# Two mixture-of-experts layers: computing only the chosen token-expert pairs, gathered and returned by indirect DMA

## The edit

`route`, `ExpertWeights` and `experts` are replaced by `sparse_ffn`. Tokens are turned into rows by a matmul with the identity, which gives the router logits in the same pass. Each of the two chosen pairs of a token gets a slot: the start of its expert's region plus its running rank among the tokens of that expert, a sum of matmuls with a triangle and with ones. GpSimd scatters the rows, each with its result index and its gate, into a DRAM buffer by 64 indirect DMAs of 128 rows. The routed work is then 23 tiles of 512 slots, each of one expert, whose start and expert the sync engine reads from a table that was computed on chip. A tile's rows are loaded and transposed, its expert's weights are loaded and split again (high on GpSimd, low on VectorE), the two matmul layers run, the result is transposed back, multiplied by the gates and scattered to its token's row by four indirect DMAs. In the end the two results of each token are read back, transposed and summed on TensorE and added to `x`. In the first mixture the shared expert's 8 chunks are run ahead of the tiles. Unused slots of the last tile of a region are padded with zero rows.

The diff, cut to its core:

```diff
--- before.py
+++ after.py
-def route(nc, stage, xn, w_router, identity_dram, gates_dram, guard, weights):
-    ...
-class ExpertWeights:
-    ...
-def experts(nc, stage, x, xn, gates_dram, weights, shared, widths, x_out=None):
-    ...
+REGION = N + W
+SLOT_ROW = P + 2
+TILES_MAX = 23
+SPARE = TILES_MAX - 2 * N // W
+PADS = 8 + SPARE
...
+def sparse_ffn(nc, stage, x, xn, w_router, consts, guard, shared, widths, pack_dram, bias_dram, xs_dram, y_dram,
+               scattered, y_out, x_out=None):
...
+    FIRST = CHUNKS if shared else 0
+    ITEMS = FIRST + TILES_MAX
+    ROWS_RING, W_RING, YT_RING = len(y_out), 3, 3
...
+                def load_rows(n):
+                    if n >= ROWS_RING:
+                        out_done(sp, n - ROWS_RING)
+                    at = sp.value_load(table[0:1, n:n + 1], min_val=0, max_val=E * REGION + (SPARE - 1) * W)
+                    sp.dma_start(slot_rows[:, n % ROWS_RING, :, :], xs_dram[bass.ds(at, W), :].rearrange(
+                        "(s p) r -> p s r", p=P)).then_inc(slot_in[n % ROWS_RING], 16)
...
+                sp.wait_ge(scattered, 16 * 2 * TILES)
+                for n in range(2):
+                    load_rows(n)
+                for n in range(2, TILES_MAX):
+                    load_rows(n)
+                    load_weights(n)
+                for n in range(TILES_MAX - ROWS_RING, TILES_MAX):
+                    out_done(sp, n)
+                for c in range(CHUNKS):
+                    for k in range(2):
+                        src = y_dram[k * N + c * W:k * N + (c + 1) * W, :].rearrange("(s p) d -> p s d", p=P)
+                        sp.dma_start(y_back[:, c, k, :, :], src).then_inc(y_in[c], 16)
...
+                def turn_in(q):
+                    n = q - FIRST
+                    if n == 0:
+                        pe.wait_ge(slots_ready, 2)
+                    pe.wait_ge(slot_in[n % ROWS_RING], (n // ROWS_RING + 1) * 16)
+                    if n:
+                        pe.wait_ge(x_low, q)
+                    for k in range(4):
+                        last = nc.tensor.transpose(in_ps[:, k * P:(k + 1) * P], slot_rows[:, n % ROWS_RING, k, 0:P],
+                                                   idwr[:, 0:P])
+                    last.then_inc(in_mm, 1)
...
+                def expert_up(q):
...
+                            for k, (wi, m) in enumerate(PASSES):
+                                last = nc.tensor.matmul(up_ps[0:widths[b], bank(q, b, i), :], w[:, wi, at:at + widths[b]],
+                                                        xt_part[m][:, q % 2, :], start=k == 0, stop=k == 2)
+                        last.then_inc(up_mm, 1)
...
+                def expert_down(q):
...
+                            last = nc.tensor.matmul(y_ps[:, q % 2, :], w[0:widths[b], wi, UPW + b * P:UPW + (b + 1) * P],
+                                                    hid_part[m][0:widths[b], q % 2, b, :],
+                                                    start=b == 0 and k == 0, stop=b == B - 1 and k == 2)
+                    last.then_inc(y_mm, 1)
...
+                def turn_back(q):
+                    n = q - FIRST
+                    pe.wait_ge(y_taken, q + 1)
+                    if n:
+                        pe.wait_ge(back_taken, n)
+                    for k in range(4):
+                        last = nc.tensor.transpose(back_ps[:, k * P:(k + 1) * P], y_t[:, q % 2, k * P:(k + 1) * P],
+                                                   idwr[:, 0:P])
+                    last.then_inc(back_mm, 1)
...
+                for g in range(GROUPS):
+                    if g >= 4:
+                        pe.wait_ge(rows_ready, g - 3)
+                    for t in range(3 * g, min(3 * g + 3, TILES)):
+                        last = nc.tensor.matmul(up_ps[:, g % 4, t % 3 * ROW:(t % 3 + 1) * ROW], xn[:, t * P:(t + 1) * P],
+                                                idwr[:, :], start=True, stop=True)
+                    last.then_inc(logit_mm, 1)
...
+                pe.wait_ge(chosen_ready, 1)
+                ranks = back_ps[:, 0:TILES * E].rearrange("p (t e) -> p t e", e=E)
+                nc.tensor.matmul(ranks, below[:, :], chosen[:, :, :], start=True, stop=False)
+                for back in range(1, TILES):
+                    last = nc.tensor.matmul(ranks[:, back:TILES, :], ones[:, :], chosen[:, 0:TILES - back, :],
+                                            start=False, stop=back == TILES - 1)
+                last.then_inc(rank_mm, 1)
...
+                for q in range(ITEMS):
+                    expert_up(q)
+                    if q >= 1 and q + 1 == FIRST:
+                        expert_down(q - 1)
+                    if is_tile(q + 1) and q + 1 < ITEMS:
+                        turn_in(q + 1)
+                    if q >= 1 and q + 1 != FIRST:
+                        expert_down(q - 1)
+                    if is_tile(q - 2):
+                        turn_back(q - 2)
+                expert_down(ITEMS - 1)
+                turn_back(ITEMS - 2)
+                turn_back(ITEMS - 1)
...
                 for c in range(CHUNKS):
+                    pe.wait_ge(y_in[c], 32)
...
+                        pe.wait_ge(summed, c - 3)
+                    for k in range(4):
+                        for i in range(2):
+                            last = nc.tensor.matmul(up_ps[:, c % 4, k * P:(k + 1) * P], y_back[:, c, i, k, :], idwr[:, 0:P],
+                                                    start=i == 0, stop=i == 1)
+                    last.then_inc(sum_mm, 1)
...
+                def take_x(q):
...
+                    if is_tile(q):
+                        act.wait_ge(in_mm, q - FIRST + 1)
...
+                    nc.scalar.copy(xt_part[0][:, q % 2, :], src).then_inc(x_high, 1)
...
+                for q in range(ITEMS):
+                    if q >= 2:
+                        act.wait_ge(y_mm, q - 1)
+                    if shared and is_tile(q):
+                        act.wait_ge(bias_in[(q - FIRST) % W_RING], ((q - FIRST) // W_RING + 1) * 16)
+                    if not shared and q >= 2:
+                        take_y(q - 2)
+                    for b in range(B):
+                        act.wait_ge(up_mm, q * B + b + 1)
+                        to, src = hid[0:widths[b], q % 2, b, :], up_ps[0:widths[b], bank(q, b, 0), :]
+                        if shared:
+                            nc.scalar.activation(to, src, ACT.Gelu, bias=bias_of(q)[0:widths[b], b:b + 1]).then_inc(act_ready, 1)
+                        else:
+                            nc.scalar.activation(to, src, ACT.Silu).then_inc(act_ready, 1)
...
+                pool.wait_ge(rows_copied, 1)
+                pool.wait_ge(marked, 4)
+                for k in range(2):
+                    if k:
+                        take_w_high(0)
+                    pool.wait_ge(slots_ready, k + 1)
+                    for t in range(TILES):
+                        nc.gpsimd.indirect_dma_start(
+                            xs_dram, bass.IndirectOffsetOnAxis(slot_of[:, k, t:t + 1], 0),
+                            rows[:, k, t, 0:SLOT_ROW], None).then_inc(scattered, 16)
+                for i in range(TILES_MAX + 3):
+                    if i + 1 < TILES_MAX:
+                        take_w_high(i + 1)
+                    n = i - 3
+                    if n < 0:
+                        continue
+                    pool.wait_ge(back_taken, n + 1)
+                    for k in range(4):
+                        nc.gpsimd.indirect_dma_start(
+                            y_dram, bass.IndirectOffsetOnAxis(
+                                slot_rows[:, n % ROWS_RING, k, P:P + 1].bitcast(mybir.dt.uint32), 0),
+                            y_rows[:, n % YT_RING, k, :], None).then_inc(y_out[n % ROWS_RING], 16)
...
+                nc.vector.tensor_tensor(chosen[:, :, :], pick1[:, :, :], pick2[:, :, :], ALU.add).then_inc(chosen_ready, 1)
...
+                    nc.vector.tensor_tensor(rows[:, k, :, P + 1], best[:, :], total[:, :], ALU.mult).then_inc(marked, 1)
...
+                for k, pick in enumerate((pick1, pick2)):
+                    done(nc.vector.tensor_tensor(pick[:, :, :], pick[:, :, :], rank[:, :, :], ALU.mult))
+                    done(nc.vector.tensor_reduce(goal[:, :], pick[:, :, :], AX.X, ALU.add))
+                    nc.vector.tensor_copy(slot_of[:, k, :], goal[:, :]).then_inc(slots_ready, 1)
...
+                def take_x_low(q):
+                    src = in_ps[:, :] if is_tile(q) else xn[:, q * W:(q + 1) * W]
+                    dve.wait_ge(x_high, q + 1)
+                    nc.vector.tensor_tensor(xt_part[1][:, q % 2, :], src, xt_part[0][:, q % 2, :],
+                                            ALU.subtract).then_inc(x_low, 1)
...
+                def take_low(q, b):
+                    at = (slice(0, widths[b]), q % 2, b, slice(0, W))
+                    dve.wait_ge(high_ready, q * B + b + 1)
```

(109 more changed lines are left out.)

443 lines of the change are left out of this document (216 added, 227 removed).

## The computation

```python
# first mixture (F = 512, biases, gelu, a shared expert)
shared = gelu(x @ W1s + b1s) @ W2s + b2s
rw = softmax(x @ Wr);  topw, topi = top_k(rw, 2);  topw = topw / sum(topw)
mask = sum(one_hot(topi, 8) * topw[..., None], axis=-2)
h = gelu(einsum('bsd,edf->bsef', x, W1p) + b1p)
priv = einsum('bsef,efd->bsed', h, W2p) + b2p
out = shared + einsum('bsed,bse->bsd', priv, mask)
# second mixture (H = 341, no biases)
h = silu(einsum('nc,ehc->neh', flat, w1)) * einsum('nc,ehc->neh', flat, w3)
y = einsum('neh,ech->nec', h, w2)
out = einsum('ne,nec->nc', gates, y)      # gates: top 2 of softmax, renormalised
```

## Where the time went without the edit

| | before |
|---|---|
| median of 3 runs | 2453.97 us |
| the profiled execution's own time | 2452.89 us |
| span of its trace | 2451.1 us |
| mean granted TensorE clock | 0.931 of full |
| PE busy | 2209.8 us (90%), 9168 matmuls |
| DVE busy | 1769.6 us (72%) |
| ACT busy | 1494.4 us (61%) |
| POOL busy | 199.8 us (8%) |
| DMA | 200.55 MB, 82 GB/s on average |

### Its profile

How to read it: one execution, slowest core, us unless ns; L and a number is a source line. 1 busy time by engine, 2 the same in 40 slices (tenths; PEclk the granted TensorE clock), 3 DMA queues, 4 the chain that set the end, 5 groups by cost and what they waited for, 6 DMA issues and landing times. The chain is left out here.

```text
span 2451.1 us, 26843 instructions
## 1 busy us (share of the span) xinstructions
PE 2209.8 (90%) x9168; PEld 1337.0 (55%) x9168; DVE 1769.6 (72%) x2182; ACT 1494.4 (61%) x1836; POOL 199.8 (8%) x110
## 2 busy tenths in 40 slices
PE   7999976799999963499999999999999367999999
PEld 2444433688888722255555555555555135777777
DVE  2888864677777726677789779978987236888888
ACT  2344432678888724787777778777777023555555
POOL 0000003000000002000012003001300230000000
PEclk7999986899999975799999999999999668999999
DMA  2799951312211021500222022012100213113110
GB/s 106 239 306 306 304 184 44 71 36 52 51 34 35 22 85 69 189 25 25 68 67 68 27 91 71 29 46 81 46 29 25 77 56 71 35 41 62 34 34 34
DMA packets 98490, 200.55 MB, mean 82 GB/s; under 512 B 6465, under 2 KB 56641, under 8 KB 88641
## 3 DMA queue, kind: packets, MB, share of 16 engines
q1 hardware_dynamic: 98386, 199.26, 27.1%
HBM read 165.41 MB, written 33.83 MB: 81 GB/s over the span
## 5 line engine op out<-in xcount | busy, mean ns | idle before, releaser
L1278 ACT ACTIVATE rows_masks<-rows_u,attn_big_gap 128x1024 fp8e4<-128x1024 f32 x640 | 681.6, 1139 | 140.7 <-PE rows_sel_ps L1158 134.6
L1158 PE MATMUL rows_sel_ps<-rows_masks,attn_vz 128*102 128x512 fp8e4 x2048 | 483.5, 382 | 29.3 <-DVE rows_masks L1337 29.3
L727 DVE TENSOR_TENSOR ffn_hid_low<-ffn_hid,ffn_hid_high 128x512 fp32r<-128x512 f32 (+1 forms) x480 | 333.1, 707 | 113.3 <-ACT ffn_hid_high L683 107.4
L1158 PEld LDWEIGHTS rows_sel_ps<-rows_masks,attn_vz 128*102 128x102 bf16 x2048 | 254.7, 127 | 258.7 <-issue 76.8
L1337 DVE TENSOR_TENSOR rows_masks<-rows_masks,rows_edges 128x1024 int32<-128x1024 int32 x256 | 327.8, 1280 | 17.3 <-ACT rows_masks L1278 16.9
L1322 DVE TENSOR_SCALAR rows_masks<-rows_u,attn_gap 128x1024 fp8e4<-128x1024 f32 x384 | 293.4, 792 | 13.7 <-PE rows_sel_ps L1158 10.8
L683 ACT CAST ffn_hid_high<-ffn_hid 128x512 fp32r<-128x512 f32 (+1 forms) x480 | 289.3, 620 | 16.3 <-DVE ffn_hid L759 16.3
L1164 PE MATMUL rows_pair_ps<-rows_edges,attn_vz 128*102 128x512 fp8e4 x1024 | 257.7, 379 | 0.0
L694 ACT ACTIVATE ffn_hid<-ffn_up_ps,experts_bup 128x512 f32<-128x512 f32 x288 | 199.2, 696 | 64.6 <-PE ffn_up_ps L668 64.0
L275 PE MATMUL graph_feat_ps<-graph_sim,graph_g 128*128 128x512 f32 x512 | 231.9, 596 | 5.0 <-ACT graph_sim L305 5.0
L305 ACT ACTIVATE graph_sim<-graph_sim 128x2048 f32<-128x2048 f32 x64 | 122.5, 1913 | 157.8 <-DVE graph_sim L343 157.8
(11 more groups left out here) (170 smaller groups left out, 2975.0 us busy)
## 6 DMA issues: line engine op xcount, KB each, us to landing
graph_adj<-adj SPq DMA_DIRECT2D x64, 1024.0 KB, 7.9
ffn_gates<-gates SPq DMA_DIRECT2D x16, 2048.0 KB, 14.6
edge_bytes<-graph_edges SPq DMA_DIRECT2D x64, 256.0 KB, 8.3
rows_u<-u_rows SPq DMA_DIRECT2D x32, 512.0 KB, 5.0
rows_edges<-edge_bytes SPq DMA_DIRECT2D x32, 512.0 KB, 3.6
rows_rho<-rho_rows SPq DMA_DIRECT2D x32, 204.0 KB
s_rows<-nodes_s_b SPq DMA_DIRECT2D x16, 256.0 KB, 2.7
rows_s<-s_rows SPq DMA_DIRECT2D x16, 256.0 KB, 4.0
```

The costliest lines, as they stand in the source:

```text
L727: nc.vector.tensor_tensor(hid_part[1][at], hid[at], hid_part[0][at], ALU.subtract).then_inc(low_ready, 1)
L1158: return nc.tensor.matmul(sel_ps[0:2 * PART, 2 * i + half, :], vz[:, j, h // 2, at:at + 2 * PART], masks[:, slot, j % 2, i, half * W:(half ...
L1278: last = nc.scalar.activation(masks[:, entry % RING, j, i, :], u[:, n % 2 * 2 + i, :], ACT.Sigmoid, bias=big_gap[:, 2 * e + j, h:h + 1], s ...
```

## Timing with the edit

The kernel now needs 6.6% less time.

The kernel with the change takes 2293.28 us (median; 2289.38 to 2296.72), against 2453.90 us before: a ratio of 0.9345 with a 95% interval of 0.9328 to 0.9361. It is 161 us faster; the prediction was 2295 us with a range of 2180 to 2410. The profiled execution took 2289.38 us, its span is 2287.6 us.

The account below looks back on a forecast made before the run. TensorE was taken to bound both expert stages. Scatter, tiles and drain sum to 80 + 195 + 40 = 315 against 407 and 80 + 218 + 45 = 343 against 408: 157 us less, 2297; predicted 2295 us, between 2180 and 2410.

Parts of the forecast that it names:

- Removed matmul work: Both expert stages: 1728 matmuls each become 744 (174 us) and 621 (145 us); by that alone 488 us would go.
- The price of an indirect scatter: GpSimd's 64 row scatters ahead of the first tile: 1.25 us each, taken from bounds of 0.54 and 1.26 us.
- The rival of 2.5 us a scatter: Both expert stages: scatters take 160 us, tiles 11.2 us each, 2575 us in all; chance of slower 0.11.
- routing, both stages, to the first scatter: Ahead of each expert stage: stays near its 45 us, since gate transposes leave and rank matmuls come.
- row scatter to the first tile: Ahead of the tiles: 64 scatters take 80 us a stage, under which the first stage hides its shared chunks.
- 23 tiles, first mixture: First expert stage: 8.5 us a tile with handoffs between four in-order engines, 195 us.
- 23 tiles, second mixture: Second expert stage: 9.5 us a tile with handoffs between four in-order engines, 218 us.
- drain, read-back, store: End of each expert stage: about 40 us more, entered as 40 in the first and 45 in the second.

## Looking back

### Why the prediction was right

**Removed matmul work is the cause of the gain, by the count of tiles.** The prediction said that 1728 matmuls a stage, which bound both expert stages (405 us busy of 406, 402 of 408), become 744 and 621, and that the stages then cost a tile's period times 23 and a fixed part. The second half of this is what runs show: with 31 tiles instead of 23 the kernel took 2435.5 us, 142 us more than the change's 2293.3, and 142 / 8 = 17.8 us for one tile in each mixture, near the 10.1 + 7.9 us of the trace. 23 such pairs are 414 us; the two dense stages were 814 us (406 + 408). Of the 400 us between, 236 go back: 180 between the first scatter and the first tile, 83 for the drains, the read-back and the store, and 11 elsewhere, less 38 saved in routing. The 164 us that are left are the difference of the two traces (2451.1 and 2287.6 us); the medians differ by 161. That matmuls bound the dense stages is read from the trace before; no run took matmuls out of them.

**The price of an indirect scatter was taken right, from bounds.** The prediction took 1.25 us, between 0.54 us for a load that the sync engine issues and 1.26 us for a subtraction on GpSimd; the trace has 1.27 us, 0.97 busy and 0.30 to the next. The stretch of 64 was put at 80 us a stage, and 64 of 1.27 are 81; to the first prepared tile it was 90.6 and 89.5 us, with the last landing, the load and the first transposes behind it. The rival of 2.5 us a scatter, which would have made the kernel slower, is ruled out. That GpSimd's issue sets this stretch is shown too: with plain DMAs for the results (which leave out the return to token order) the kernel took 2262.3 us, and with the rows placed by plain DMAs as well (which leaves out the sorting by expert) 2194.9, 67 less: 30 in the first mixture, where the shared chunks cover the rest, and 37 in the second, where TensorE stands still in the kernel with the change (0.00 us busy of 84.6). It is not the whole stretch: 61 and 52 us still passed without the scatters, the latter because in the second mixture the padding, the first weights and their cast then stood in the way.

**Four terms were mis-sized, and they cancel.** The stages by their terms, predicted and measured; the last row is the rest of the program, the difference of the positions of its parts in the two traces:

| term | predicted us | measured us | difference |
|---|---|---|---|
| routing, both stages, to the first scatter | 45 + 45 | 26.3 + 25.9 | -38 |
| row scatter to the first tile | 80 + 80 | 90.6 + 89.5 | +20 |
| 23 tiles, first mixture | 195 (8.5 each) | 232 (10.1 each) | +37 |
| 23 tiles, second mixture | 218 (9.5 each) | 182 (7.9 each) | -36 |
| drain, read-back, store | 40 + 45 | 37 + 46 | -2 |
| everything else | 0 | 11 | +11 |

The differences add up to -8 us, and the prediction's own sum of 2297 less 8 is the 2289 us of the profiled execution. That 2295 came within 2 us of the median of 2293 is luck: the errors of the two tiles, +37 and -36, cancel, and the time saved in routing more than pays for the rest. The range was wide enough for any one of the four to be off by itself.

**The tile of the first mixture** was put at 8.5 us, as handoffs between four engines. That handoffs and not matmuls would set it was right, but it took 10.1 us, by a wait that the prediction does not have: the place of the bias columns, free only when the tile three back is through, ties the load of a tile's weights to an output just taken, and VectorE stands 4.8 us a tile for weights that it then has to split before anything else. With six places instead of three, and nothing else changed, the tile fell to 7.6 us and the kernel to 2238.8 us, 54.5 us less. Of the runs that compute all that the change does, no other took anything off. Without the wait the tile is shorter than the 8.5 us that were predicted.

**The tile of the second mixture** was put higher, at 9.5 us, without a reason; it has 27 matmuls where the first's has 24, but only eight ScalarE instructions where the prediction counted nine or ten for a tile. It has no bias and so no such wait, and took 7.9 us. With the wait added there the tile took 13.5 us and the kernel 2413.6, 120 us more, which is twice what that wait costs in the first mixture; there the weight split stands ahead of a product that TensorE's banks wait for, and TensorE's wait for it rose from 7.9 to 99.9 us.

**TensorE no longer binds the first mixture, and hardly the second.** With one pass of matmuls instead of three the kernel took 2283.6 us, only 10 less: the first mixture's tile did not move (10.2 us), the second's went from 7.9 to 7.45. With six places for the bias columns the trace shows GpSimd next in line in the first mixture: it goes from one weight cast through four scatters to the next in 7.5 us without a wait on another engine that the profile shows. TensorE is busy 149 of 167 us in the same tiles, and no run there took GpSimd's work away, so this is a reading and not shown. In the kernel with the change, plain DMAs in place of the result scatters gave only 0.15 us a tile: in the first mixture the wait for the weights stays, and in the second TensorE is then busy 160 of 171 us. Most of the 31 us that they gave came elsewhere, 17 of them from the two drains.

**Routing**, the choice of experts ahead of each stage, was held at 45 us because the rank matmuls came in for the gate transposes. It fell to 26, counted to the first scatter. The 64 logit instructions took 9.6 us instead of 13.8. A type conversion on VectorE, which stood in the chain for 7.3 us beside GpSimd's split of the weights, takes 0.3 us while the logits are made. And the exchange was not even: from the first gate transpose, by way of DRAM and the split of the first tokens, to the first expert matmul 13.7 us passed before (433.28 to 446.99), and from the first rank matmul to the first scatter 7.3 now (423.48 to 430.81). The first of those transposes in the timeline of the kernel before, first mixture:

```profile
433.28 1.44 PE L505 MATMUL route_gate_ps<-route_ident,route_prob 128*8 128x128 f32 x6 [17.29 <-DVE route_prob L563]
```

These are readings of the two traces; no run took the three apart. Of the 11 us outside the stages, 4 stand between the first mixture's last addition and the next layer norm; the rest was not followed.

### What to carry to other kernels

When a dense stage is cut to its chosen work, price the new stage by the period of one tile and the stretches that stand ahead of the first and behind the last, not by the matmuls that remain: here the first mixture's period was set by a wait for a small buffer, and 60 bytes more of it per partition gave a third as much again as the whole change (54.5 us beside 161). For every load in the tile's loop ask which instruction frees its place, and what its consumer holds up, in order, while it waits. Indirect DMAs are issued one after another by GpSimd, so their count times their period, here 64 times 1.27 us, stands ahead of the first tile unless independent work (the shared expert here) is run under it. Ask also what would stand in that place next: without the scatters 37 us went in the second mixture, and not 81.

### What the runs showed of the hardware

An indirect scatter of 128 rows kept GpSimd 0.97 us and came every 1.27 us; the data of the row scatters landed 2.4 us after issue in the median, so GpSimd's busy time is not the transfer's. The page "Perfetto Trace Analysis" of the Trainium skill (section "DMA Instruction — SWDGE (GPSIMD)") says the same, that the profiled interval ends when the descriptors are made and not when the data have moved; the trace agrees, 0.97 us against 2.4. A plain DMA of 4096 rows of the same length, in the run that placed the rows so, kept GpSimd 1.7 to 1.9 us, less than two scatters of 128 rows.

Some scatters took 1.1 to 2.0 us instead of 0.97, as the first two of a tile in the run with six places for the bias columns, 1.96 and 1.49 us. The traces show what they have in common. In the kernel with the change 88 scatters began at least 0.2 us before the end of a VectorE instruction that works on 128 partitions with both inputs in SBUF (the weight split L946, the hidden split L921, and L915 in the shared chunks). Each of them ended 0.83 to 0.87 us after that instruction did, 40 with GpSimd's own weight cast just ahead and 48 without. Another 41 began as far inside an instruction with an input in PSUM (L932, L941, L963) and took 0.95 to 0.97 us. In the run with six places the weight split ends at 602.04 us and the first scatter at 602.90, the hidden split at 603.85 and the second scatter at 604.69, while the third, which begins inside L932, takes 0.97. There this is 1.5 us of GpSimd's 7.5 us a tile. Why GpSimd waits, the traces do not show.

Two kernels show what GpSimd can do to a short VectorE instruction. The kernel before converts the 256 ranks of a partition to float32 while GpSimd subtracts the low part of the weights. Its timeline in the first mixture:

```profile
414.08 9.88 POOL L523 TENSOR_TENSOR experts_down_low<-staged_down,experts_down_high 128x4608 fp32r<-128x4608 f32 x1
...
416.83 7.28 DVE L542 CAST route_rank<-route_rank_i 128x256 f32<-128x256 int32 x1
```

The same conversion in the kernel after, with no GpSimd instruction beside it:

```profile
406.82 0.29 DVE L855 CAST ffn_rank<-ffn_rank_i 128x256 f32<-128x256 int32 x1
```

7.28 us against 0.29, and the long one ends within 0.2 us of GpSimd's instruction (424.11 and 423.96). The page "SBUF — State Buffer" of the Trainium skill (section "Who interferes with whom") says that a cast on VectorE can take the port pair that it shares with GpSimd, and that whoever comes first then blocks the other for its whole instruction; the trace of the kernel before agrees, with GpSimd first.

TensorE did not run what was left of its work at the same speed: with one pass of matmuls instead of three the granted clock in the first mixture's tiles went from 0.85 to 0.65, and it was busy 117 us instead of 187 for half as many matmuls and transposes. The wait for the weights shows in it as well, over the 22 periods of each run: in the first mixture the clock was 0.84 with the wait (TensorE busy 177 of 222 us) and 0.98 without it (149 of 167), in the second 0.98 without it (161 of 174) and 0.84 with it (193 of 296).
